# A transformer block on one core: where the upper-layer products and the joined weights are put in PSUM, which engine copies around a gelu, and when the statistics' steps run

## The chip, the core and the metric

The kernel runs on one core of a Trainium2 chip. The metric is the device time of one execution in microseconds. The kernel before takes 3782.93 us, the median of 3 runs (3781.73 to 3785.0).

## The reference

The input is 2 sequences of 1024 tokens with 128 features. Three parts follow each other: a stack of six layers, a global attention, and the same stack once more.

```python
x = x + 0.5 * ffn_stack(layernorm(x))       # 6 layers, below
x = x + attention(layernorm(x), Wq, Wk, Wv) # softmax over all 1024 keys
x = x + 0.5 * ffn_stack(layernorm(x))

# one layer of the stack
x = attn_layer(shift_tokens(x)) + x  # 16 heads of 64, l2-normed q and k, rotary, window of 32 tokens and the 32 before
x = ffn_layer(shift_tokens(x)) + x   # layernorm, W1 to 2 x 341, a * gelu(gate), W2
```

All data are fp32. `shift_tokens` moves half of the features by one token.

## The kernel before, in words

Every engine has its own program, written out by hand. The work of a stack is cut into 384 slots: 6 layers, 16 tiles of 128 tokens each, 4 groups of 4 heads each. In slot m each engine issues its steps of a software pipeline in the order in which `slot(h, m)` lists them, h being the stack (0 or 1). TensorE's part in a slot is:

- the query/key product of group m into one of two halves of `QK2` (L501 to L503; the trace calls the tensor b_qk),
- a segment in the bank b_pt: transposes of the probabilities (L534) of group m-14, and, in some slots, a transpose of the input (L514), one of XN (L519) or the second feed-forward product (L529, "down"),
- the transposes of the rotated queries and keys of group m-8 into the bank b_t, `TPS_` (L543), which ScalarE copies out as QT and KT (L734, L735),
- in odd slots the scores of the two groups m-11 and m-10 into the two halves of `S2`, b_s, opened by a mask product (L595, then L575); VectorE takes their maximum (L880) and ScalarE makes the exponentials (L743), all eight in the following even slot,
- the attention output of group m-15 (L614),
- the values product of group m-12 into b_v (L651), which ScalarE copies out (L727).

Two kinds of work come on top in some slots. The joined weights, value weights times output weights (L561, four slots of each layer, slots 10 to 13), are made in the half of `QK2` that the slot does not use, half of them before the values product and half after it, and VectorE copies them to WVO (L955) and writes a small cell GRS (L957) that lets the next query/key product go. The upper-layer products of the feed-forward part (L638 to L640, "up") go to the same half of `QK2`; they are made for a block of 4 tiles, that is 16 slots, in six slots of it. VectorE reads the first three into GS (L946); after ScalarE's gelu over GS (L796, with a table load before and after it) VectorE multiplies the other three into HT (L950).

The table `USUAL` says in which slot of a block (counted from its first slot) each step of the feed-forward part is issued; for the last three blocks of a stack there are other tables. Each stack has 24 blocks, so slot 46 of one block is slot 30 of the next. Before an upper product XN must be normed (statistics, RSTD, Newton steps on VectorE, XN on GpSimd at L414), transposed, and split by ScalarE into XNH (L791) and by GpSimd into XNL (L441). XTH (L779, ScalarE) and XTL (L437, GpSimd) are the same split of the attention input.

Before, an upper product waits for the readers of the bank in the slot before (`rotprod_done`: QKC, QKS on VectorE, L900 to L902), and the query/key product of the slot after it waits for VectorE's read (`fill_read`). Each engine carries out its instructions in order.

Of the kernel before, what the change touches and what calls it, by code (L numbers as in the profile page):

```python
# [15 lines left out]
P = 128  # L16
# [8 lines left out]
GH = 4  # L25
# [23 lines left out]
BLOCK_22 = dict(USUAL, up=(47, 48, 49, 51, 52, 53), down=(55, 56, 57, 58))  # L49
BLOCK_23 = dict(stats=(20, 24, 28, 32), rstd=(33,), newton=(33,), xn=(34, 34), xnT=(35, 36, 37, 38), xnh=(38,), xnl=(39,),  # L50
                up=(39, 40, 41, 43, 44, 45), gelu=(42,), down=(46, 47, 48, 49))
# [8 lines left out]
def slot_active(n):  # L60
    return 0 <= n < SLOTS

# [77 lines left out]
SEG, FILL = running(has_segment), running(has_fill)  # L140

# [16 lines left out]
def build(nc, x, wq, wk, wv, wqkv, wvt, qk_rows, qk_swap_rows, wo, ln_g, ln_b, w1, b1, w2,  # L158
          rope_cos, rope_sin, ident, masks, out):
    with ExitStack() as ctx:  # L160
# [97 lines left out]
        wvo_half = sem("wvo_half"); scores_half = sem("scores_half"); wvo_ready = sem("wvo_ready"); tab_ready = sem("tab_ready")  # L258
# [28 lines left out]
        def _(sp):  # L287
# [38 lines left out]
            def slot(h, m):  # L326
# [17 lines left out]
                if l is not None and h * LAYERS + l + 1 < ALL_LAYERS:  # L344
                    L = h * LAYERS + l
                    sp.wait_ge(wvo_ready, GROUPS * (L + 1))
                    load_wv(L + 1)
# [131 lines left out]
        def _(pe):  # L479
# [4 lines left out]
            def slot(h, m):  # L484
# [5 lines left out]
                if slot_active(n):  # L490
# [8 lines left out]
                    if m > FIRST and has_fill(h, m - 1):  # L499
                        pe.wait_ge(fill_read, FILL[h, m - 1])  # L500
# [45 lines left out]
                bank = QK2[:, (m + 1) % 2, :]  # L546

                def bank_free():
                    if slot_active(m - 1):
                        pe.wait_ge(rotprod_done, N(m - 1) + 1)  # L550
                    elif FILL[h, m] > 1:
                        pe.wait_ge(fill_read, FILL[h, m] - 1)
# [35 lines left out]
                if pair:  # L588
# [34 lines left out]
                if wi is not None:  # L623
                    bank_free()
                    if wi[1] == 0:
                        pe.wait_ge(wv_in, 32 * (h * LAYERS + wi[0] + 1))
                    joined(0).then_inc(wvo_half, 1)
                u = up_item(m)
# [506 lines left out]
```

## Time and profile before

| | |
|---|---|
| median of 3 runs | 3782.93 us |
| profiled execution, its own time | 3774.58 us |
| its span | 3772.8 us |
| mean granted TensorE clock | 0.983 |
| TensorE (PE) busy | 3438.2 us, 91% |
| VectorE (DVE) busy | 2933.2 us, 78% |
| ScalarE (ACT) busy | 2823.3 us, 75% |
| GpSimd (POOL) busy | 2369.5 us, 63% |

The profile names an engine, the line of the kernel, the operation and the tensors as output<-inputs. "PEld" is the load of weights into TensorE, which overlaps with matmuls. What stands in brackets or behind the bar as "idle before" is time in which the engine stood still just ahead of the instruction, with the instruction whose end released it. The granted clock is a share of full speed: 1.00 is 2.4 GHz, 0.50 is 1.2 GHz.

### The profile page before, as it was taken

How to read it: one execution, taken by the hardware profiler on the slowest of the kernel's cores; microseconds unless marked ns; L12 is line 12 of the kernel's file. 1: busy time of each engine (PE TensorE's matmuls, PEld its weight loads, DVE VectorE, ACT ScalarE, POOL GpSimd, SP SyncE). 2: the span in 40 equal slices, each digit the busy share in tenths (PEclk: the TensorE clock that was granted, in tenths of full speed). 3: DMA queues.
4: the chain of work that ended last, by engine and by line, in shares of the span. 5: the costliest groups of instructions: out<-in, count | busy, mean ns of one | idle time of the engine just before them, and what ended most of it. 6: DMA issues, size and time to landing. Idle time of an engine off the chain costs nothing.

```text
span 3772.8 us, 175219 instructions
## 1 busy us (share of the span) xinstructions
PE 3438.2 (91%) x72227; PEld 2589.7 (69%) x72227; DVE 2933.2 (78%) x8365; ACT 2823.3 (75%) x10178; POOL 2369.5 (63%) x3082
## 2 busy tenths in 40 slices
PE   5999999999999999999668999999999998998997
PEld 4776776776777777776446777777777776776775
DVE  6887887887887887886457887887887887887884
ACT  3887887887887887787226887787887887887884
POOL 5775775675675676674006765765765765775662
PEclk9999999999999999999889999999999999999998
DMA  3001001000100100100001001001001001000000
GB/s 84 17 14 27 16 11 31 18 12 21 28 10 20 28 14 20 27 13 8 3 5 38 10 17 30 13 16 28 17 16 28 16 17 27 17 16 10 10 11 16
DMA packets 167544, 73.28 MB, mean 19 GB/s; under 512 B 117720, under 2 KB 164320, under 8 KB 166752
## 3 DMA queue, kind: packets, MB, share of 16 engines
q1 hardware_dynamic: 166752, 62.07, 6.6%
q8 instruction: 577, 9.45, 1.0%
q14 instruction: 215, 1.76, 0.1%
HBM read 35.81 MB, written 1.05 MB: 10 GB/s over the span
## 4 chain that ended last, share of the span: by engine, by line
PE 43%; ACT 26%; issue 13%; POOL 10%; DVE 7%; DMA 0%; SPq 0%; POOLq 0%; DVEq 0%; ACTq 0%
ACT PR L743 13%; PE b_v L651 9%; PE b_out L614 5%; PE b_s L575 5%; POOL QKR L426 4%; PE b_t L543 3%; PE b_qk L501 3%; ACT SQ L752 3%; PE b_pt L529 3%; PE b_qk L638 2%; PE b_s L595 2%; ACT VR L727 2%; ACT GS L796 2%; PE b_qk L502 2%; PE b_qk L503 2%
## 5 line engine op out<-in xcount | busy, mean ns | idle before, releaser
L743 ACT ACTIVATE PR<-b_s,BIAS,RN 128x64 f32<-128x64 f32 x3072 | 1212.7, 426 | 58.7 <-DVE BIAS L884 46.7
L426 POOL TENSOR_TENSOR QKR<-QKC,QKS 128x512 f32<-128x512 f32 x768 | 982.0, 1279 | 14.3 <-DVE QKS L902 12.0
L727 ACT ACTIVATE VR<-b_v 128x512 f32<-128x512 f32 x768 | 479.7, 625 | 583.7 <-PE b_v L651 583.1
L651 PE MATMUL b_v<-WVO,XTF 128*32 128x128 f32 x24576 | 833.0, 275 | 4.0 <-ACT VR L727 3.5
L420 POOL TENSOR_TENSOR PR<-PR,RSUM 128x256 f32<-128x256 f32 x768 | 472.1, 615 | 474.5 <-DVE RSUM L964 474.0
L651 PEld LDWEIGHTS b_v<-WVO,XTF 128*32 128x32 f32 x24576 | 649.8, 110 | 129.5 <-issue 98.4
L743 ACT ACTIVATION_READ_ACCUMULATOR PR<-b_s,BIAS,RN 128x1 f32 x3072 | 700.1, 228 | 0.0
L437 POOL TENSOR_TENSOR XTL<-XTF,XTH 128x128 fp32r<-128x128 f32 x192 | 87.7, 457 | 841.4 <-ACT XTH L779 733.8
L900 DVE TENSOR_TENSOR QKC<-b_qk,TABC 128x512 f32<-128x512 f32 x768 | 527.3, 687 | 80.6 <-ACT SQ L752 57.1
L752 ACT ACTIVATE SQ<-b_qk 128x512 f32<-128x512 f32 x768 | 485.5, 632 | 75.6 <-PE b_qk L503 75.5
L931 DVE TENSOR_REDUCE SS<-SQ 128x8 f32<-128x512 f32 x768 | 517.6, 674 | 0.0
L614 PE MATMUL b_out<-VR,PT 128*32 128x128 f32 x12096 | 495.6, 279 | 0.0
L433 POOL TENSOR_TENSOR QKR<-QKR,RN 128x256 f32<-128x256 f32 x768 | 471.4, 614 | 0.0
L543 PE MATMUL b_t<-IDF,QKR 128*128 128x128 f32 x3072 | 463.5, 274 | 1.5 <-ACT KT L735 1.5
L501 PE MATMUL b_qk<-WQH,XTH 128*128 128x512 f32 x768 | 386.4, 503 | 84.9 <-DVE GRS L957 48.0
L880 DVE TENSOR_REDUCE b_s<-b_s 128x4 f32<-128x256 f32 x768 | 322.7, 420 | 106.5 <-PE b_s L575 104.9
L543 PEld LDWEIGHTS b_t<-IDF,QKR 128*128 128x128 f32 x3072 | 361.4, 141 | 4.5 <-issue 2.9
L614 PEld LDWEIGHTS b_out<-VR,PT 128*32 128x32 f32 x12096 | 289.1, 109 | 99.4 <-issue 64.6
L575 PE MATMUL b_s<-KT,QT 64*32 64x64 f32 x24576 | 350.3, 223 | 0.6 <-PE b_s L575 0.2
L734 ACT ACTIVATE QT<-b_t 128x256 f32<-128x256 f32 x768 | 317.6, 413 | 29.1 <-PE b_t L543 22.6
L575 PEld LDWEIGHTS b_s<-KT,QT 64*32 64x32 f32 x24576 | 225.8, 106 | 158.3 <-issue 157.0
L735 ACT ACTIVATE KT<-b_t 128x256 f32<-128x256 f32 x768 | 322.4, 420 | 0.0
(140 smaller groups left out, 6051.4 us busy)
## 6 DMA issues: line engine op xcount, KB each, us to landing
WQR<-wqkv SPq DMA_DIRECT2D x48, 256.0 KB, 3.1
XSA<-X SPq DMA_DIRECT2D x384, 32.0 KB
XSA<-X SPq DMA_DIRECT2D x384, 31.8 KB
WVT<-wvt SPq DMA_DIRECT2D x12, 512.0 KB, 4.5
WO<-wo SPq DMA_DIRECT2D x12, 512.0 KB, 5.5
XSA<-X SPq DMA_DIRECT2D x336, 0.2 KB
W<-w SPq DMA_DIRECT2D x12, 341.0 KB, 3.3
W<-w SPq DMA_DIRECT2D x12, 128.0 KB
```

The lines of the kernel that those rows point to most:

```text
L420: pool.tensor_tensor(pr, pr, RSUM[:, s % 4, :].unsqueeze(1).unsqueeze(3).to_broadcast([P, 2, GH, WIN]), ALU.mult).then_inc(probs_ready, 1)
L426: pool.tensor_tensor(QKR[:, n % QKR_RING, :], QKC[:, n % 2, :], QKS[:, n % 2, :], ALU.add).then_inc(rot_added, 1)
L501: mm(QK2[:, n % 2, :], XTH[:, T % 2, :], WQH[:, q % WQ_RING, :], start=True, stop=False)
L543: last = tr(TPS_[:, i * P:(i + 1) * P], QKR[:, s % QKR_RING, i * P:(i + 1) * P], IDF[:, :])
L575: return mm(S2[rows, s % 2, i * KEYS:(i + 1) * KEYS], QT[dims, s % 4, pr, rows], keys, start=False, stop=True, skip_group_check=True)
L614: last = mm(OUTP[rows, 0:P], PT[:, s % 2, blk, rows], VR[:, vt, g, vw * P:(vw + 1) * P], start=(g == 0 and blk == 0), stop=(g == GROUPS - ...
L651: last = mm(VPS[i * WIN:(i + 1) * WIN, w * P:(w + 1) * P], XTF[:, T % XTF_RING, w * WIN:(w + 1) * WIN], WVO[:, i, g, :], start=True, stop= ...
L727: A(VR[:, (s // GROUPS) % 2, s % GROUPS, :], VPS[:, :], ACT.Copy).then_inc(v_ready, 1)
L743: e = A(PR[:, s % 4, :, i, :], S2[:, s % 2, i * KEYS:(i + 1) * KEYS].rearrange("p (a b) -> p a b", a=2), ACT.Exp, bias=BIAS[:, s % 2, i:i ...
L752: A(SQ[:, n % 2, :], QK2[:, n % 2, :], ACT.Square).then_inc(squared, 1)
L900: dve.tensor_tensor(qc, raw, tab(TABC, 0, DH), ALU.mult)
L931: dve.tensor_reduce(SS[:, T % 2, g, :], SQ[:, n % 2, :].rearrange("p (h d) -> p h d", d=DH), AX.X, ALU.add).then_inc(summed, 1)
```

## The change

The upper-layer products are written to the halves of `S2`, at the very end of a slot, and in the usual blocks always in even slots (46, 48, 50, 52, 54, 56), so to the first half. They wait for the exponentials of the slot's first group, and the mask product of the next slot waits for VectorE's read. The joined weights are made in `TPS_`, the bank of the transposes; the first half of them waits until QT and KT of this slot are copied, and the transposes of the next slot wait for VectorE's copy. The values product stands between the two halves as before, and the upper product behind it. VectorE's reads of both move to the end of its slot, and the GRS write there goes. The query/key product loses its wait for these reads.

Around a gelu, which stays in slot 50, VectorE copies QT and KT in the slot after it and the values two slots after it, where ScalarE did. RSTD, the Newton steps and XN move from slots 34 to 37 to slots 36 to 38. In the last two blocks of a stack most steps are one to two slots earlier, and there the RSTD of the last block comes one slot behind the gelu of the block before; before it came one slot ahead of it.

```diff
-USUAL = dict(stats=(21, 25, 29, 33), rstd=(34,), newton=(35,), xn=(36, 37), xnT=(39, 40, 43, 44), xnh=(45,), xnl=(46,),
-             up=(47, 48, 49, 52, 53, 54), gelu=(50,), down=(58, 62, 66, 70))
+USUAL = dict(stats=(21, 25, 29, 33), rstd=(36,), newton=(37,), xn=(38, 38), xnT=(39, 40, 43, 44), xnh=(45,), xnl=(46,),
+             up=(46, 48, 50, 52, 54, 56), gelu=(50,), down=(58, 62, 66, 70))
-FIRST, END = -4, SLOTS + 34
+FIRST, END = -4, SLOTS + 32
...
+def bank_read(h, m):
+    return max((FILL[h, k] for k in range(FIRST, m) if k % 2 == m % 2 and up_item(k) is not None), default=0)
...
-                    if m > FIRST and has_fill(h, m - 1):
-                        pe.wait_ge(fill_read, FILL[h, m - 1])
                     mm(QK2[:, n % 2, :], XTH[:, T % 2, :], WQH[:, q % WQ_RING, :], start=True, stop=False)
...
+                    if wvo_item(m - 1) is not None:
+                        pe.wait_ge(fill_read, FILL[h, m - 1])
                     for i in range(4):
                         last = tr(TPS_[:, i * P:(i + 1) * P], QKR[:, s % QKR_RING, i * P:(i + 1) * P], IDF[:, :])
...
-                        last = mm(bank[:, i * P:(i + 1) * P], WVT[dims, q, :], WO[dims, q, :], start=True, stop=True, skip_group_check=True)
+                        last = mm(TPS_[:, i * P:(i + 1) * P], WVT[dims, q, :], WO[dims, q, :], start=True, stop=True, skip_group_check=True)
...
                     if s >= 2:
                         pe.wait_ge(exp_done, N(s))
+                    if up_item(m - 1) is not None:
+                        pe.wait_ge(fill_read, FILL[h, m - 1])
...
                 if wi is not None:
-                    bank_free()
+                    if slot_active(m - LAG_T):
+                        pe.wait_ge(qkT_ready, N(m - LAG_T) + 1)
...
                 u = up_item(m)
                 if u is not None:
-                    bank_free()
+                    pe.wait_ge(exp_done, N(min(m - LAG_EXP, SLOTS - 1)) + 1)
+                    if bank_read(h, m):
+                        pe.wait_ge(fill_read, bank_read(h, m))
...
-                    mm(bank, wh, XNH[:, :], start=True, stop=False)
+                    mm(S2[:, m % 2, :], wh, XNH[:, :], start=True, stop=False)
...
                 if s % 2 == 0:
-                    values(m)
+                    if not gelu_holds(m, 2):
+                        values(m)
...
                         values(m + 1)
                         squares(m + 1)
-                        queries_keys(m + 1)
...
+                s = m - LAG_VR
+                if slot_active(s) and gelu_holds(m, 2):
+                    dve.wait_ge(v_done, N(s) + 1)
+                    dve.tensor_copy(VR[:, (s // GROUPS) % 2, s % GROUPS, :], VPS[:, :]).then_inc(v_ready, 1)
...
+                s = m - LAG_T
+                if slot_active(s) and gelu_holds(m, 1):
...
+                    dve.tensor_copy(QT[:, s % 4, :, :], TPS_[:, 0:2 * P].rearrange("p (a b) -> p a b", a=2))
...
-                    dve.tensor_copy(WVO[:, :, g, :], QK2[:, (m + 1) % 2, :].rearrange("p (i c) -> p i c", i=GH)).then_inc(wvo_ready, 1)
-                    dve.wait_ge(wvo_ready, GROUPS * (h * LAYERS + l) + g + 1)
-                    dve.memset(GRS[:, 0, 1:2], 0.0).then_inc(fill_read, 1)
+                    dve.tensor_copy(WVO[:, :, g, :], TPS_[:, :].rearrange("p (i c) -> p i c", i=GH)).then_inc(fill_read, 1)
```

How the change moves instructions, at three places. TensorE, before, from the attention output of slot 47 of a block to its values product; the first upper-layer product is L638:

```order
L614 MATMUL b_out<-VR,PT 32x128 [waits x_tile,v_ready,pt_read]
L614 MATMUL b_out<-VR,PT 32x128 x6
L575 MATMUL b_s<-KT,QT 32x64 [waits scores_half]
L575 MATMUL b_s<-KT,QT 32x64 x15
L638 MATMUL b_qk<-XNH,W1H 128x512 [waits w1_ready,xn_low,rotprod_done]
L639 MATMUL b_qk<-XNL,W1H 128x512
L640 MATMUL b_qk<-XNH,W1L 128x512
L651 MATMUL b_v<-WVO,XTF 32x128 [waits v_ready]
```

TensorE, after, from the values product of slot 46 on (L642 is the values product, L658 to L660 the upper product, L509 to L511 the query/key product, L542 and L553 the transposes):

```order
L642 MATMUL b_v<-WVO,XTF 32x128 [waits v_ready]
L642 MATMUL b_v<-WVO,XTF 32x128 x15
L658 MATMUL b_s<-XNH,W1H 128x512 [waits xn_low,w1_ready,fill_read,exp_done]
L659 MATMUL b_s<-XNL,W1H 128x512
L660 MATMUL b_s<-XNH,W1L 128x512
L509 MATMUL b_qk<-WQH,XTH 128x512 [waits rotprod_done]
L510 MATMUL b_qk<-WQL,XTH 128x512
L511 MATMUL b_qk<-WQH,XTL 128x512
L542 MATMUL b_pt<-IDF,PR 128x128 [waits probs_ready,pt_read]
L542 MATMUL b_pt<-IDF,PR 128x128
```

The product that waits for XNL (`xn_low`) stood behind the scores of slot 47 and stands now ahead of all of slot 47.

ScalarE, before, from the values and squares of slot 51, which stand at the end of slot 50, through the gelu to the first exponentials of slot 52:

```order
L727 ACTIVATE VR<-b_v 128x512 [waits v_done]
L752 ACTIVATE SQ<-b_qk 128x512 [waits summed,qk_done]
L734 ACTIVATE QT<-b_t 128x256 [waits rotT_done]
L735 ACTIVATE KT<-b_t 128x2x128
L779 ACTIVATE XTH<-XTF 128x128 [waits xT_full]
L785 ACTIVATE LV<-MV,EPS 128x4 [waits stats_done]
L787 ACTIVATE RSTD<-LV 128x4 [waits rstd_log]
L796 ACT_TABLE_LOAD
L796 ACTIVATE GS<-GS 128x1536 [waits fill_read]
L797 ACT_TABLE_LOAD
L727 ACTIVATE VR<-b_v 128x512 [waits v_done]
L743 ACTIVATE PR,SUM<-b_s,BIAS,RN 128x2x32 [waits bias_ready]
L743 ACTIVATE PR,SUM<-b_s,BIAS,RN 128x2x32 x3
```

ScalarE, after, the same place (L734 is the copy of the values, L759 the squares, L786 XTH, L803 the gelu, L750 the exponentials):

```order
L734 ACTIVATE VR<-b_v 128x512 [waits v_done]
L759 ACTIVATE SQ<-b_qk 128x512 [waits summed,qk_done]
L786 ACTIVATE XTH<-XTF 128x128 [waits xT_full]
L803 ACT_TABLE_LOAD
L803 ACTIVATE GS<-GS 128x1536 [waits fill_read]
L804 ACT_TABLE_LOAD
L750 ACTIVATE PR,SUM<-b_s,BIAS,RN 128x2x32 [waits bias_ready]
L750 ACTIVATE PR,SUM<-b_s,BIAS,RN 128x2x32 x3
L741 ACTIVATE QT<-b_t 128x256 [waits rotT_done]
```

RSTD (L785, L787) no longer stands ahead of the gelu, QT and KT of slot 51 and the values of slot 52 have gone to VectorE.

VectorE, before, the read of the third upper-layer product in slot 49 (L946) and what stands around it:

```order
L902 TENSOR_TENSOR QKS<-b_qk,TABS 128x8x32
L908 COPY XTF<-b_pt 128x128 [waits pt_done]
L922 COPY PT<-b_pt 128x256
L931 TENSOR_REDUCE SS<-SQ 128x8
L946 TENSOR_SCALAR GS<-b_qk,B 128x512 [waits fill_done]
L964 RECIPROCAL RSUM<-SUM 128x4 [waits probs_ready,exp_done]
L981 BN_STATS ST<-XSA 128x6 [waits shift_f2,shift_f3]
L983 BN_AGGR MV<-ST 128x2 [waits stats_made]
```

VectorE, after, from the read of the third product at the end of slot 50 (L1005) through slot 51:

```order
L1005 TENSOR_SCALAR GS<-b_s,B 128x512 [waits fill_done]
L912 TENSOR_TENSOR QKC<-b_qk,TABC 128x512 [waits rot_added,squared]
L913 TENSOR_TENSOR QKS<-b_qk,TABS 128x8x32
L914 TENSOR_TENSOR QKS<-b_qk,TABS 128x8x32
L934 COPY PT<-b_pt 128x256 [waits pt_done]
L944 COPY QT<-b_t 128x256 [waits rotT_done]
L945 COPY KT<-b_t 128x2x128
L950 TENSOR_REDUCE SS<-SQ 128x8
L963 RECIPROCAL RSUM<-SUM 128x4 [waits probs_ready,exp_done]
```

The read was followed by RSUM (L964) and the statistics of its own slot and is now the last of its slot, and slot 51 has the copies QT and KT (L944, L945).

## Rows read from the trace of the kernel before

**Rows 1.** Groups of TensorE by line: busy us, mean ns, idle before, releasers.

```profile
L501 PE MATMUL b_qk<-WQH,XTH 128*128 128x512 f32 x768 | 386.4, 503 | 84.9 <-DVE GRS L957 48.0 <-DVE HT L950 16.3 <-DVE QKS L902 8.1
...
L638 PE MATMUL b_qk<-XNH,W1H 128*128 128x512 f32 x288 | 146.9, 510 | 96.9 <-DVE QKS L902 72.9 <-POOL XNL L441 8.3 <-DVE HT L950 7.0
L595 PE MATMUL b_s<-MASK,IDB 128*128 128x256 bf16 x768 | 146.6, 272 | 54.6 <-ACT PR L743 53.0
```

**Rows 2.** Stretches: us, busy time of each engine, granted clock, DMA share, GB/s.

```profile
1198.88:1223.87 24.99, 20.87 (x405) 16.26 (x402) 15.29 (x45) 14.81 (x53) 8.46 (x12) 1.00 0.07 18
1278.82:1294.37 15.55, 15.39 (x373) 12.19 (x369) 13.85 (x41) 13.66 (x52) 10.77 (x15) 1.00 0.11 30
1365.58:1420.91 55.33, 51.78 (x1118) 38.82 (x1114) 44.75 (x126) 44.32 (x158) 40.07 (x55) 1.00 0.05 10
```

**Rows 3.** Timeline, second to third slot with joined weights: start, us, instruction, idle before.

```profile
1210.61 0.69 DVE L955 COPY WVO<-b_qk 128x512 f32<-128x512 f32 x1 [2.88 <-PE b_qk L561]
...
1211.51 0.40 DVE L880 TENSOR_REDUCE b_s<-b_s 128x4 f32<-128x256 f32 x1
...
1211.58 0.47 PE L501 MATMUL b_qk<-WQH,XTH 128*128 128x512 f32 x1 [1.00 <-DVE GRS L957]
...
1212.14 0.40 ACT L743 ACTIVATE PR<-b_s,BIAS,RN 128x64 f32<-128x64 f32 x1 [1.54 <-DVE BIAS L884]
...
1213.95 0.40 ACT L735 ACTIVATE KT<-b_t 128x256 f32<-128x256 f32 x1
...
1213.97 0.71 PE L561 MATMUL b_qk<-WO,WVT 64*128 64x128 f32 x4
```

**Rows 4.** Timeline of slots 46 and 47 of a block.

```profile
1365.72 0.60 ACT L727 ACTIVATE VR<-b_v 128x512 f32<-128x512 f32 x1 [0.53 <-PE b_v L651]
...
1369.25 0.50 PE L501 MATMUL b_qk<-WQH,XTH 128*128 128x512 f32 x1
...
1370.45 0.34 ACT L779 ACTIVATE XTH<-XTF 128x128 fp32r<-128x128 f32 x1
...
1370.87 0.46 POOL L437 TENSOR_TENSOR XTL<-XTF,XTH 128x128 fp32r<-128x128 f32 x1 [2.17 <-PE b_t L543]
...
1371.28 1.28 POOL L441 TENSOR_TENSOR XNL<-XN,XNH 128x512 fp32r<-128x512 f32 x1
...
1372.66 0.47 PE L638 MATMUL b_qk<-XNH,W1H 128*128 128x512 f32 x1 [0.20 <-issue]
```

**Rows 5.** Timeline around a gelu, slots 51 to 53.

```profile
1393.09 1.48 ACT L796 ACTIVATE GS<-GS 128x1536 f32<-128x1536 f32 x1
...
1394.59 1.28 ACT L797 ACT_TABLE_LOAD   x1
...
1396.12 0.50 PE L638 MATMUL b_qk<-XNH,W1H 128*128 128x512 f32 x1 [1.48 <-DVE QKS L902]
...
1398.48 0.47 PE L501 MATMUL b_qk<-WQH,XTH 128*128 128x512 f32 x1 [0.39 <-DVE HT L950]
...
1400.75 0.38 PE L595 MATMUL b_s<-MASK,IDB 128*128 128x256 bf16 x2 [0.57 <-ACT PR L743]
```

**Rows 6.** Stretches, idle and dense, with the granted clock behind POOL's column.

```profile
1394.65:1396.12 1.47, 0.00 (x1) 0.00 (x1) 1.47 (x5) 1.46 (x2) 1.47 (x3) 1.00 0.00 0
1794.74:1797.81 3.07, 0.00 (x1) 0.03 (x1) 1.15 (x4) 3.01 (x4) 1.71 (x3) 0.74 0.01 3
...
1895.79:1898.37 2.58, 0.00 (x1) 0.03 (x1) 2.39 (x9) 0.00 (x0) 0.00 (x0) 1.00 0.00 0
1898.60:1905.43 6.83, 5.66 (x13) 2.96 (x12) 0.00 (x0) 1.08 (x2) 0.00 (x0) 0.50 0.01 2
1760.19:1764.52 4.33, 4.33 (x86) 2.42 (x86) 0.00 (x0) 0.89 (x3) 0.00 (x0) 0.50 0.01 4
1400.75:1403.30 2.55, 2.55 (x85) 1.55 (x85) 0.82 (x2) 1.73 (x6) 2.23 (x4) 1.00 0.02 6
3700.84:3704.25 3.41, 3.41 (x59) 2.09 (x60) 0.29 (x1) 0.07 (x1) 0.00 (x0) 0.50 0.02 5
```

More of the change, by code:

```diff
@@ L61, in slot_active, with gelu_holds @@
     return 0 <= n < SLOTS
+def gelu_holds(m, k):
+    return block_at(m - k, "gelu") is not None
 def tile_at(m, at, step):
@@ L627, in slot @@
                     joined(0).then_inc(wvo_half, 1)
+                s = m - LAG_V
+                if slot_active(s):
+                    l, T, g = s // LAYER, s // GROUPS, s % GROUPS
+                    if s >= 1:
+                        pe.wait_ge(v_ready, N(s))
+                    if s % LAYER < GROUPS:
+                        pe.wait_ge(fill_read, FILL[h, LAYER * l + WVO_AT + g])
+                    for w in range(WINS):
+                        for i in range(GH):
+                            last = mm(VPS[i * WIN:(i + 1) * WIN, w * P:(w + 1) * P], XTF[:, T % XTF_RING, w * WIN:(w + 1) * WIN], WVO[:, i, g, :],
+                                      start=True, stop=True, skip_group_check=True)
+                    last.then_inc(v_done, 1)
                 u = up_item(m)
                 if u is not None:
-                    bank_free()
+                    pe.wait_ge(exp_done, N(min(m - LAG_EXP, SLOTS - 1)) + 1)
+                    if bank_read(h, m):
+                        pe.wait_ge(fill_read, bank_read(h, m))
                     b, k, part = u
@@ L637, in slot @@
                     wh, wl = [w[:, part, k * P:(k + 1) * P] for w in (W1H, W1L)]
-                    mm(bank, wh, XNH[:, :], start=True, stop=False)
-                    mm(bank, wh, XNL[:, :], start=False, stop=False)
-                    mm(bank, wl, XNH[:, :], start=False, stop=True).then_inc(fill_done, 1)
-                s = m - LAG_V
-                if slot_active(s):
-                    l, T, g = s // LAYER, s // GROUPS, s % GROUPS
-                    if s >= 1:
-                        pe.wait_ge(v_ready, N(s))
-                    if s % LAYER < GROUPS:
-                        pe.wait_ge(wvo_ready, GROUPS * (h * LAYERS + l) + g + 1)
-                    for w in range(WINS):
-                        for i in range(GH):
-                            last = mm(VPS[i * WIN:(i + 1) * WIN, w * P:(w + 1) * P], XTF[:, T % XTF_RING, w * WIN:(w + 1) * WIN], WVO[:, i, g, :],
-                                      start=True, stop=True, skip_group_check=True)
-                    last.then_inc(v_done, 1)
+                    mm(S2[:, m % 2, :], wh, XNH[:, :], start=True, stop=False)
+                    mm(S2[:, m % 2, :], wh, XNL[:, :], start=False, stop=False)
+                    mm(S2[:, m % 2, :], wl, XNH[:, :], start=False, stop=True).then_inc(fill_done, 1)
                 if wi is not None:
@@ L754, in slot @@
                 s = m - LAG_EXP
-                held, holds = block_at(m - 1, "gelu") is not None, block_at(m, "gelu") is not None
+                held, holds = gelu_holds(m, 1), gelu_holds(m, 0)
                 if s % 2 == 0:
-                    values(m)
+                    if not gelu_holds(m, 2):
+                        values(m)
                     exponentials(s)
@@ L997, in slot @@
                     dve.scalar_tensor_tensor(r, lv, 1.5, r, ALU.add, ALU.mult).then_inc(rstd_ready, 1)
+                u = up_item(m)
+                if u is not None:
+                    b, k, part = u
+                    l = b // CT
+                    dve.wait_ge(fill_done, FILL[h, m])
+                    made, bias = S2[:, m % 2, :], B1[:, k, l, part:part + 1]
+                    if part:
+                        dve.tensor_scalar(GS[:, k, :], made, bias, None, ALU.add).then_inc(fill_read, 1)
+                    else:
+                        B = h * HBLOCKS + b
+                        dve.wait_ge(gelu_ready, B + 1)
+                        dve.scalar_tensor_tensor(HT[:, B % 2, k, :], made, bias, GS[:, k, :], ALU.add, ALU.mult).then_inc(fill_read, 1)
+                wi = wvo_item(m)
+                if wi is not None:
+                    l, g = wi
+                    dve.wait_ge(fill_done, FILL[h, m])
+                    dve.tensor_copy(WVO[:, :, g, :], TPS_[:, :].rearrange("p (i c) -> p i c", i=GH)).then_inc(fill_read, 1)
                 d = down_item(m)
```

35 lines of the change are left out of this document (8 added, 27 removed).

## The prediction

> **What bounds the kernel now.** I read the groups by line of TensorE first, then stretches of single slots, then the timeline around the places that the change touches. In the slots without extra work TensorE never stands still: four slots take 15.55 us and it is busy for 15.39 [rows 2]. There the kernel can only be as fast as its matmuls. The idle time hangs on three groups [rows 1]: the query/key product (84.9 us, of it 48.0 behind GRS, the small write after the copy of a joined weight, and 16.3 behind HT), the upper-layer product (96.9, of it 72.9 behind QKS, the readers of the shared bank) and the mask product that opens the scores (54.6, behind ScalarE's exponentials). In stretches: four slots with joined weights take 24.99 us with 20.87 busy, so 4.12 idle; the twelve slots in which a block's six upper-layer products lie take 55.33 with 51.78 busy, so 3.55 idle [rows 2]. With 12 layers and 44 blocks whose products lie beside other work that is 49 and 156 us.
>
> **Part 1, joined weights into the bank of the transposes.** Removed: the query/key product of the next slot no longer waits for the copy (1.00 us idle [rows 3]); in its stead the transposes wait for it, which come about 1.1 us later in TensorE's order, while the copy needs 0.69. That wait is hidden. Added: the first half of the products must wait until QT and KT have left the bank. In an odd slot ScalarE copies them early. In an even slot they come behind four exponentials. Before, the copy of the weights began at 1210.61 and KT was done at 1213.95 + 0.40 = 1214.35, 3.74 later; it now begins at about the start of the slot, while TensorE reaches the products 2.39 after its start, less a wait of 0.12 of its own (1211.58 to 1213.97) [rows 3]. So the third of the four slots waits 3.8 - 2.3 = 1.5 us, and the first, whose exponentials are not late, some 0.2. Bounds of what is left per layer: 0 (all four hidden, a gain of 4.1) and 4.1 (no gain). I take 1.7: a gain of 4.12 - 1.7 = 2.4, by 12 layers 29 us.
>
> **Part 2, upper-layer products at the end of even slots, in the score bank.** The six products stay, so TensorE's busy time does not change. What falls away are the waits for the shared bank: around a gelu 1.48 before the fourth product, 0.39 before the next query/key product and 0.57 before the scores [rows 5]. After the change ScalarE still loses two table loads of 1.28 and a gelu of 1.48, but VectorE takes the copies of the transposes one slot later and of the values two slots later, so that TensorE can run on. Worked through with these durations, the exponentials of slot 52 are done about 0.2 us after TensorE is ready for the product of that slot, and the second set before the mask product of slot 53; I leave 0.2 of idle time there. VectorE gets two copies of 256 columns (ScalarE needs 0.40 for one; I take the same) and one of 512 (0.69 [rows 3]) more per block, 1.5 us, ScalarE as much less. VectorE is busy for 44.75 of the 55.33 us [rows 2], so that fits; if that cover is gone, it costs up to 1.5 us a block, 66 us.
>
> A new wait comes in at the first product, which moves from the end of odd slot 47 to the end of even slot 46. It needs XNL, and XNL stands on GpSimd behind XTL, which needs XTH, which ScalarE makes after eight exponentials. The places of XNH and XNL are not moved. In the trace the last values product of slot 46 is followed by the next query/key product at 1369.25; XTH starts at 1370.45, XTL at 1370.87, XNL at 1371.28 and takes 1.28; the first upper-layer product starts at 1372.66 [rows 4]. Today the scores of slot 47 cover this. After the change TensorE stands before this product with the rest of slot 47 queued behind it: 1372.66 - 1369.25 = 3.41 us. This is nearly fixed, because ScalarE's chain starts with the copy that waits for the values product at the start of slot 46 (1365.72), so a faster TensorE moves both ends. VectorE, too, has its read of this product at the end of slot 46 and the rotation products of slot 47 behind it; that delay is caught up in the share of time that VectorE has free [rows 2]. Idle time per block after: 3.41 + 0.2 = 3.61 against 3.55: +0.06, by 44 blocks +3 us. Bounds: 0 idle if the wait were not there (-156), and 3.61 + 1.5 (+69).
>
> **Part 3, smaller edits.** In the ten layers that have both, slot 14 follows the last joined weight, so its exponentials start one copy (0.69) and a handshake later, and XNL with them: 10 x 0.75 = +7.5 us. The steps of the statistics two slots later put four XN operations in one slot of GpSimd; it still has idle time in these slots (40.07 of 55.33 busy [rows 2]), and the transposes that need XN are a slot away: 0, at most 0.5 a block. At the end of each half the chain of the last block now meets a gelu on ScalarE before its own RSTD (before: after it), 4 us later, but upper-layer products of the block before run beside it; between -2 and +8 us for both halves, I take +2.
>
> Sum with TensorE's clock as it is: -29 + 3 + 7.5 + 2 = -16.5 us. The profiled execution took 3774.6 us, the median of the runs shown is 3782.9, that is 8.3 more; so 3758 in a profiled execution, 3766 as a median.
>
> **TensorE's clock.** The wait is of another length than those of today. Idle stretches of 1.47 us, which stand in every block, leave the granted clock at 1.00. The idle stretch of 3.07 at the end of the first half and that of 2.58 in the global attention do not: the clock is at half (1.2 GHz instead of 2.4) from within the one and right after the other, for 6.83 us after the second [rows 6]. In a dense stretch it was at half for 3.41 us with TensorE busy all the time [rows 6]. The same instructions, from the mask product to the values product, took 4.33 us at half and 2.55 at full clock [rows 6], so each us at half clock loses 1 - 2.55/4.33 = 0.41 us. For 3.41 to 6.83 us at half that is 1.4 to 2.8 us for each wait; I take 2.1. I expect the fall at nine waits in ten, since 3.41 is longer than either example: 44 x 0.9 x 2.1 = 83 us. Bounds: 0 and 44 x 2.8 = 123.
>
> The Trainium skill says the same in its page "TensorE: Matmul & The Clock Gate", section "Why this matters for your kernels": long idle gaps between bursts of matmuls put the engine back to the half rate. By that rule the sum above is wrong for this change and the time goes up; without it, the time would be 3766. The trace agrees for the stretches of 3.07 and 2.58 us and has no such stretch in the blocks.
>
> **Forecast.** -16.5 + 83 = +66.5: 3841 in the profiled execution, 3849 as a median.
>
> **Rivals.**
> 1. The clock holds, since TensorE was fully busy right before and after the wait, unlike in the two examples. For it: no block of today shows a fall. Against it: the fall after only 2.58 us. Time: 3766, faster than before. It decides from the point where fewer than 16.5/92 = 18% of the waits (at 2.1 us each) lower the clock.
> 2. The wait for XNL does not stand in the way (it is met earlier, or TensorE arrives later). For it: nothing in the rows; only an earlier XTH could do it. Time: 3766 - 150 = 3616.
> 3. VectorE becomes late around the gelu: it stands in order behind three waits in slots 51 to 53, now holds the copies that free the bank of the transposes, and the Newton steps follow in slot 53. Price 1.5 us a block: 3849 + 66 = 3915; with a holding clock 3832.
> 4. The half clock stays longer than 6.83 us after each wait, as after the first half's end, where waits follow each other: 10 us would lose 4.1 each, 180 us in all: 3946. Against it: behind the wait TensorE is busy without a gap.
>
> **How the numbers follow.** Forecast 0.68, rival 1 0.14, rival 2 0.04, rival 3 0.08, rival 4 0.06. The forecast's own range is 3810 (3766 with 1.4 us at seven waits in ten) to 3895 (2.8 at all, and 6 more for part 3). The range for 8 in 10 reaches down to rival 1 and up to the forecast's end: 3764 to 3900. A measurement of this kernel can tell 0.2% from no change, 7.6 us. Faster: rivals 1 and 2, 0.18. Slower: the forecast and rivals 3 and 4, less a little for a mix in which gain and loss cancel, 0.77. The same: 0.05.
>
> **What the profile of the changed kernel would show.** Right: the first upper-layer product of a block idles some 3.4 us before it with XNL as releaser, about 150 us in its group; the granted clock, 0.983 over the whole, falls to about 0.95, with stretches at 0.5 behind these waits; the query/key product has no idle time behind the copy of the joined weights, and its group falls below 30 us; the second product of a slot with joined weights waits for KT in one slot of four. The waits of 1.48 and 0.57 at the gelu are gone. Wrong: a granted clock of 0.98 (rival 1); no idle time behind XNL (rival 2); idle time of TensorE behind QT, KT or VR of VectorE (rival 3).

## The result and the profile after

The changed kernel takes 3760.8 us (median of 4 runs, 3751.65 to 3761.9), the kernel before in the same series 3782.33 us (4 runs, 3781.29 to 3785.0). The ratio is 0.9937, 95% interval 0.9919 to 0.9954: it became 0.6% faster. Forecast were 3849 us and a slower kernel. The profiled execution of after took 3761.9 us with a span of 3760.1; the one of before had a span of 3772.8. The page of after begins with the span; its first table gives the busy time of each engine and its share of the span:

```profile
span 3760.1 us, 175183 instructions
...
PE 3410.8 (91%) x72227; PEld 2668.2 (71%) x72227; DVE 2867.8 (76%) x8449; ACT 2779.9 (74%) x10046; POOL 2373.4 (63%) x3082
```

TensorE is busy for 27.4 us less than before (3438.2) and idle for 3760.1 - 3410.8 = 349.3 us instead of 334.6, 14.7 more. So the kernel did not become faster by waiting less. That it is busy for less time is the more striking since its mean granted clock fell, from 0.983 to 0.963.

The groups of TensorE by line in after (busy us, mean ns, idle before, releasers) answer to [rows 1]:

```profile
L509 PE MATMUL b_qk<-WQH,XTH 128*128 128x512 f32 x768 | 368.9, 480 | 16.0 <-DVE QKS L914 9.3 <-POOL XTL L447 6.4 <-issue 0.3
...
L599 PE MATMUL b_s<-MASK,IDB 128*128 128x256 bf16 x768 | 153.5, 283 | 27.2 <-ACT PR L750 18.1 <-issue 8.2 <-DVE GS L1005 0.6
L658 PE MATMUL b_s<-XNH,W1H 128*128 128x512 f32 x288 | 149.3, 518 | 176.6 <-POOL XNL L451 143.9 <-ACT PR L750 21.4 <-issue 7.7
...
L563 PE MATMUL b_t<-WO,WVT 64*128 64x128 f32 x384 | 70.7, 306 | 20.9 <-ACT KT L742 20.7
```

L509 is L501 of before, L599 is L595, L658 is L638. The query/key product lost the wait behind the copy of the joined weights and the one behind HT (84.9 to 16.0), the mask product half of its wait (54.6 to 27.2), and the joined weights (L563) got one of 20.9 for KT, of it 17.5 in the third of the four slots and nearly all before the first half of the products. The upper-layer product went from 96.9 to 176.6: the waits for the shared bank are gone, and XNL has come in. The list of waits counts the one for XNL (us in total, times, longest):

```profile
PE b_s L658 <- POOL XNL L451: 143.9, 42, 4.0
```

The stretches answer to [rows 2]: four slots with joined weights, four without extra work, and the twelve slots 46 to 57 of a block; then the wait for XNL in that block, what follows it, and what follows that (columns as there, the granted clock behind POOL's):

```profile
1197.64:1219.90 22.26, 20.75 (x406) 16.24 (x402) 14.59 (x43) 14.74 (x53) 11.65 (x15) 1.00 0.08 20
1275.75:1291.32 15.57, 15.39 (x374) 12.21 (x370) 14.13 (x43) 13.68 (x52) 11.84 (x15) 1.00 0.11 29
1361.18:1416.64 55.46, 51.31 (x1118) 40.82 (x1114) 43.17 (x127) 43.16 (x155) 39.67 (x55) 0.97 0.05 10
1364.92:1368.40 3.48, 0.00 (x0) 0.03 (x1) 0.00 (x0) 1.96 (x10) 1.93 (x3) 1.00 0.10 22
1368.50:1371.91 3.41, 3.41 (x11) 2.73 (x12) 1.98 (x5) 0.60 (x1) 3.27 (x4) 0.51 0.10 20
1371.95:1375.00 3.05, 3.05 (x116) 2.25 (x115) 1.97 (x7) 0.74 (x3) 1.97 (x3) 1.00 0.00 0
```

The slots with joined weights lost 2.73 us (24.99 to 22.26), the quiet ones nothing. The twelve slots of a block took as long as before (55.33 to 55.46), though TensorE now stands still for 3.48 us at one place and works at half clock for 3.41 us behind it. Something there must have become shorter. The timeline of slot 46 (start, us, instruction, idle before) shows the wait and its chain, to be held against [rows 4]:

```profile
1363.86 1.06 PE L642 MATMUL b_v<-WVO,XTF 128*32 128x128 f32 x32
...
1366.06 0.34 ACT L786 ACTIVATE XTH<-XTF 128x128 fp32r<-128x128 f32 x1
...
1366.47 0.46 POOL L447 TENSOR_TENSOR XTL<-XTF,XTH 128x128 fp32r<-128x128 f32 x1 [2.16 <-ACT XTH L786]
1366.89 1.26 POOL L451 TENSOR_TENSOR XNL<-XN,XNH 128x512 fp32r<-128x512 f32 x1
...
1368.40 0.64 PE L658 MATMUL b_s<-XNH,W1H 128*128 128x512 f32 x1 [3.49 <-POOL XNL L451]
```

XTH behind the exponentials, XTL behind XTH, XNL behind XTL, as forecast. And around the gelu, against [rows 5]:

```profile
1390.22 1.49 ACT L803 ACTIVATE GS<-GS 128x1536 f32<-128x1536 f32 x1
1391.72 1.28 ACT L804 ACT_TABLE_LOAD   x1
1392.03 0.68 DVE L897 COPY VR<-b_v 128x512 f32<-128x512 f32 x1
...
1394.73 0.50 PE L658 MATMUL b_s<-XNH,W1H 128*128 128x512 f32 x1 [0.46 <-ACT PR L750]
...
1397.36 0.38 PE L599 MATMUL b_s<-MASK,IDB 128*128 128x256 bf16 x2 [0.21 <-issue]
```

VectorE copies the values while ScalarE loads its table. Of 1.48 + 0.39 + 0.57 us are left 0.46 + 0.21. The first is there because the bank of the scores is free only when the exponentials have read it; for the second the profile names no releaser.

### The profile page after: what moved, and what is told of

It is laid out like the page before. It is cut to its first block, busy times and chain, and to the rows that moved or that the text cites. A ratio compares the mean times of both kernels' runs of the same rounds, so it can differ in the third digit from the quotient of the medians.

```text
span 3760.1 us, 175183 instructions
## 1 busy us (share of the span) xinstructions
PE 3410.8 (91%) x72227; PEld 2668.2 (71%) x72227; DVE 2867.8 (76%) x8449; ACT 2779.9 (74%) x10046; POOL 2373.4 (63%) x3082
## 4 chain that ended last, share of the span: by engine, by line
POOL 42%; issue 32%; PE 18%; ACT 5%; DVE 2%; DMA 0%; POOLq 0%; SPq 0%; DVEq 0%; ACTq 0%
POOL QKR L436 19%; POOL QKR L443 9%; POOL PR L430 6%; PE b_v L642 3%; POOL XN L424 2%; ACT PR L750 2%; PE b_out L618 2%; PE b_t L553 2%; POOL XNL L451 1%; PE b_s L577 1%; PE b_qk L509 1%; PE b_pt L537 1%; PE b_s L658 1%; POOL WQH L405 1%; PE b_qk L510 1%
## 5 line engine op out<-in xcount | busy, mean ns | idle before, releaser
L750 ACT ACTIVATE PR<-b_s,BIAS,RN 128x64 f32<-128x64 f32 x3072 | 1212.3, 424 | 35.6 <-DVE BIAS L891 35.0
L642 PE MATMUL b_v<-WVO,XTF 128*32 128x128 f32 x24576 | 838.8, 275 | 8.4 <-issue 6.8
L734 ACT ACTIVATE VR<-b_v 128x512 f32<-128x512 f32 x724 | 448.3, 619 | 490.2 <-PE b_v L642 490.2
L642 PEld LDWEIGHTS b_v<-WVO,XTF 128*32 128x32 f32 x24576 | 666.6, 110 | 50.6 <-issue 10.4
L750 ACT ACTIVATION_READ_ACCUMULATOR PR<-b_s,BIAS,RN 128x1 f32 x3072 | 691.3, 225 | 0.0
L759 ACT ACTIVATE SQ<-b_qk 128x512 f32<-128x512 f32 x768 | 480.4, 626 | 207.5 <-PE b_qk L511 207.4
L553 PE MATMUL b_t<-IDF,QKR 128*128 128x128 f32 x3072 | 478.0, 280 | 0.1
L509 PE MATMUL b_qk<-WQH,XTH 128*128 128x512 f32 x768 | 368.9, 480 | 16.0 <-DVE QKS L914 9.3
L553 PEld LDWEIGHTS b_t<-IDF,QKR 128*128 128x128 f32 x3072 | 375.3, 145 | 3.6 <-issue 3.1
L1005 DVE TENSOR_SCALAR GS<-b_s,B 128x512 f32<-128x512 f32 x144 | 108.1, 750 | 322.7 <-PE b_s L660 322.7
L741 ACT ACTIVATE QT<-b_t 128x256 f32<-128x256 f32 x724 | 294.2, 406 | 43.7 <-PE b_t L553 35.7
```

Of the source, the lines that this page charges most:

```text
L642: last = mm(VPS[i * WIN:(i + 1) * WIN, w * P:(w + 1) * P], XTF[:, T % XTF_RING, w * WIN:(w + 1) * WIN], WVO[:, i, g, :], start=True, stop= ...
L734: A(VR[:, (s // GROUPS) % 2, s % GROUPS, :], VPS[:, :], ACT.Copy).then_inc(v_ready, 1)
L750: e = A(PR[:, s % 4, :, i, :], S2[:, s % 2, i * KEYS:(i + 1) * KEYS].rearrange("p (a b) -> p a b", a=2), ACT.Exp, bias=BIAS[:, s % 2, i:i ...
L759: A(SQ[:, n % 2, :], QK2[:, n % 2, :], ACT.Square).then_inc(squared, 1)
```

## The experiments

Two questions were open. Which part of the missing 88 us (3849 less 3761) is a clock that fell less often or for less time than forecast, and which is something else? And is the price of the wait for XNL as worked out? The theory was: the wait and the clock cost what they should within some 20 us, and the rest is that an upper-layer product takes less time at its new place. The rival: the clock hardly falls. A second one: the gain came from the waits alone. The kernel before took 3782.33 us beside the changed one, 3777.99 beside the first four kernels below and 3775.51 beside the last four, so a difference between kernels of different series is uncertain by 2 to 7 us. The ratios are against the kernel before of the same series.

**The clock by itself.** TensorE repeats the first upper-layer product 13 times before it waits for XNL. The output stays the same, since the last pass starts the sum anew.

```
                     if k == 0 and part == 1:
-                        pe.wait_ge(xn_low, B + 1)
...
+                        pe.wait_ge(xn_high, B + 1)
+                        for _i in range(13):
+                            mm(S2[:, m % 2, :], wh, XNH[:, :], start=True, stop=True)
+                        pe.wait_ge(xn_low, B + 1)
```

> The changed kernel, in which TensorE fills the wait for XNL: it repeats the first matmul of the first upper-layer product (W1H with XNH, restarting the same PSUM bank each time) 13 times, about 3 us, ahead of its wait for XNL. The wait itself stays. Theory A (the 3.4 us wait lowers the granted clock, 144 us of busy time at half clock, 0.41 us lost in each): no stretches at 0.5 behind the waits, granted clock back from 0.963 to about 0.98, time 3761 - 59 = 3702 us (3690 to 3715). Rival B (the time is lost to the wait alone, the clock costs nothing): 3761 us as the changed kernel.

Measured: 3714.93 us, ratio to before 0.9832 (0.9814 to 0.9849), mean granted clock 0.983. The timeline of TensorE in slot 46 and, in the fence behind it, the stretch of these repeats:

```profile
1336.33 1.06 PE L642 MATMUL b_v<-WVO,XTF 128*32 128x128 f32 x32
1337.32 3.26 PE L659 MATMUL b_s<-XNH,W1H 128*128 128x512 f32 x13
1340.70 0.50 PE L661 MATMUL b_s<-XNH,W1H 128*128 128x512 f32 x1
```

```profile
1336.50:1339.90 3.40, 3.40 (x46) 2.78 (x36) 0.52 (x3) 2.85 (x12) 1.25 (x3) 1.00 0.08 18
1340.50:1343.50 3.00, 2.87 (x47) 2.22 (x46) 1.79 (x4) 1.03 (x3) 3.00 (x4) 1.00 0.10 20
```

The wait is as long as before, only filled, and the clock stays at 1.00 behind it. The kernel gained 46 us over after (43.8 by the spans). Between the first and the last query/key product of both halves it gained 58.3 us (3403.5 to 3345.2); at the ends of the halves the repeats cost 13. So the fallen clock costs 58 us, and matmuls that compute nothing new made a kernel faster. The rival that the clock hardly falls is out: in after, half-clock stretches stand in or behind 35 of the 42 waits.

**The wait by itself.** GpSimd makes XNL first of all in slot 46.

```
# GpSimd's slot, ahead of its division of the probabilities
+                b = block_at(m, "xnl")
+                if b is not None:
+                    pool.wait_ge(xn_high, h * HBLOCKS + b + 1)
+                    pool.tensor_tensor(XNL[:, :], XN..., XNH[:, :], ALU.subtract).then_inc(xn_low, 1)
                 s = m - LAG_PR
...
# and the same four lines removed behind XTL
```

> The changed kernel, with XNL taken out of its place behind XTL on GpSimd and put first in GpSimd's slot 46; nothing else. The theory (this order alone makes the wait): the wait of 3.4 to 4.0 us at the first upper-layer product goes in 42 blocks, about 147 us, and the half clock with it, 59 us: 3761 - 206 = 3555 us (3545 to 3580), PE idle before L658 under 30 us in all. Rival (GpSimd is nearly late elsewhere, since the chain that ended last lies on GpSimd for 42% of the span, so PR and QKR come later by 1.3 us and TensorE waits for them): 3600 us or more, with idle time before the transposes of PR or QKR.

Measured: 3547.03 us, ratio 0.9381 (0.9358 to 0.9404), clock 0.981. Its groups of TensorE:

```profile
L599 PE MATMUL b_s<-MASK,IDB 128*128 128x256 bf16 x768 | 146.5, 272 | 26.0 <-ACT PR L750 17.3 <-issue 7.8 <-DVE GS L1005 0.6
L658 PE MATMUL b_s<-XNH,W1H 128*128 128x512 f32 x288 | 146.1, 507 | 26.1 <-ACT PR L750 20.8 <-DVE HT L1009 2.5 <-POOL XNL L429 1.6
```

The idle time before the product falls from 176.6 to 26.1, and against after TensorE is idle for 153.8 us less and busy for 59.3 us less. The second number is the clock again, read another way than in the experiment before: the same instructions, the same order on TensorE. One moved operation of GpSimd is worth 214 us (213.1 by the spans).

**The joined weights alone**, put into the kernel before:

```
# TensorE, slot with joined weights
-                        last = mm(bank[:, i * P:(i + 1) * P], WVT[dims, q, :], WO[dims, q, :], ...)
+                        last = mm(TPS_[:, i * P:(i + 1) * P], WVT[dims, q, :], WO[dims, q, :], ...)
...
-                    bank_free()
+                    if slot_active(m - LAG_T):
+                        pe.wait_ge(qkT_ready, N(m - LAG_T) + 1)
...
# VectorE: the copy to WVO at the end of the slot, from TPS_; the write to GRS behind it gone
```

> The kernel before with one part of the change alone: the joined weights go to the bank of the transposes, and VectorE's copy to the end of its slot, without the GRS write. The theory (4.1 us of idle time per layer are replaced by 1.5 to 1.7): 3782 - 30 = 3752 us (3747 to 3756). Rival (the wait for QT and KT takes the place of the whole wait): 3782 us.

Measured: 3749.94 us, ratio 0.9924 (0.9909 to 0.9939), 28 us less than before. Its groups:

```profile
L501 PE MATMUL b_qk<-WQH,XTH 128*128 128x512 f32 x768 | 386.7, 503 | 42.9 <-DVE HT L953 16.3 <-DVE QKS L905 11.8 <-POOL XTL L437 7.0
...
L563 PE MATMUL b_t<-WO,WVT 64*128 64x128 f32 x384 | 70.0, 304 | 20.8 <-ACT KT L738 20.5
```

The 48.0 us behind GRS are gone, and 20.5 for KT came in. This term of the sum was right in place and size.

**The place of the products within the slot.** The kernel with early XNL, with the upper-layer product ahead of the values product instead of behind it; slots and bank stay the new ones.

```
# TensorE, end of a slot
+                u = up_item(m)
+                if u is not None:
+                    ... the three products into S2 ...
                 s = m - LAG_V
                 if slot_active(s):
                     ... the values product ...
-                u = up_item(m)
-                if u is not None:
-                    ... the three products into S2 ...
```

> The kernel of e2 with the upper-layer products ahead of the values product of the same slot, where they stood before, but still in the score bank and in the same slots. Theory (a full-width product between two groups of narrow matmuls costs more on TensorE than one next to the full-width query/key product: about 1.03 against 0.70 us in an even slot): time from start to start of these groups up by 0.33 us, 6 products in 46 blocks, 90 us more than e2, and on top idle time for the exponentials, which are waited for 1 us earlier (up to 0.4 us for each product and about 1 us for the fourth: 40 to 100 us), together 3690 to 3750 us. Rival (the place among its neighbours costs nothing): the same step of 0.9 for a product in either place, and a time above e2 by the idle time alone.

Measured: 3658.69 us, ratio 0.9687 (0.967 to 0.9704), clock 0.982: 112 us more than with the product behind the values. Forecast were 3690 to 3750, so the expectation was 31 us or more too high. Its groups of TensorE:

```profile
L599 PE MATMUL b_s<-MASK,IDB 128*128 128x256 bf16 x768 | 146.6, 272 | 15.5 <-ACT PR L749 15.3
L645 PE MATMUL b_s<-XNH,W1H 128*128 128x512 f32 x288 | 145.8, 506 | 77.1 <-ACT PR L749 64.9 <-DVE HT L1008 2.5 <-DVE GS L1004 1.1
```

TensorE is idle for 37.6 us more (233.1 against 195.5), since the product comes earlier and waits longer for the exponentials; that was forecast as 40 to 100, and 90 for the busy time. And it is busy for 73.6 us more (3425.1 against 3351.5) at the same clock and with the same instructions. Where these sit, the timelines of TensorE in slot 54 of a block show, none of them with idle time. Before:

```profile
1406.52 0.65 PE L614 MATMUL b_out<-VR,PT 128*32 128x128 f32 x16
1407.10 0.50 PE L638 MATMUL b_qk<-XNH,W1H 128*128 128x512 f32 x1
...
1407.67 0.40 PE L640 MATMUL b_qk<-XNH,W1L 128*128 128x512 f32 x1
1407.99 1.08 PE L651 MATMUL b_v<-WVO,XTF 128*32 128x128 f32 x32
1409.00 0.50 PE L501 MATMUL b_qk<-WQH,XTH 128*128 128x512 f32 x1
1409.34 0.40 PE L502 MATMUL b_qk<-WQL,XTH 128*128 128x512 f32 x1
1409.58 0.39 PE L503 MATMUL b_qk<-WQH,XTL 128*128 128x512 f32 x1
```

After:

```profile
1402.24 0.64 PE L618 MATMUL b_out<-VR,PT 128*32 128x128 f32 x16
1402.70 1.06 PE L642 MATMUL b_v<-WVO,XTF 128*32 128x128 f32 x32
1403.69 0.50 PE L658 MATMUL b_s<-XNH,W1H 128*128 128x512 f32 x1
...
1404.49 0.39 PE L509 MATMUL b_qk<-WQH,XTH 128*128 128x512 f32 x1
1404.72 0.40 PE L510 MATMUL b_qk<-WQL,XTH 128*128 128x512 f32 x1
1404.95 0.39 PE L511 MATMUL b_qk<-WQH,XTL 128*128 128x512 f32 x1
```

And with the product ahead of the values again:

```profile
1362.01 0.65 PE L618 MATMUL b_out<-VR,PT 128*32 128x128 f32 x16
1362.58 0.50 PE L645 MATMUL b_s<-XNH,W1H 128*128 128x512 f32 x1
...
1365.05 0.39 PE L511 MATMUL b_qk<-WQH,XTL 128*128 128x512 f32 x1
```

From the start of the output product (its tiles are 128*32, as those of the values) to the start of the third query/key product it is 3.06 us before, 2.71 after, and 3.04 with the old place. The steps from start to start say where. After a group of narrow tiles the first full-width product keeps TensorE for 0.34 (1409.00 to the next at 1409.34), after another full-width one for 0.23 (1404.49 to 1404.72). The change back costs as much: 0.32 from the last upper product to the values before. And the output product takes 0.58 when a full-width one follows, 0.46 when the values do. Before, TensorE went narrow, full, narrow, full; after, narrow, narrow, full, full. In the medians over the blocks that is 0.33 us for each product in an even slot and 0.20 for one that used to stand in an odd slot, where fewer such changes fall away. From before to after this makes 3 x 0.33 + 3 x 0.20 = 1.6 us a block, 70 us over 44 blocks. In this experiment all six products stand in even slots in both kernels, so the steps would give 6 x 0.33 x 44 = 87 us, against 73.6 measured; the 14 between are not placed.

The loads of the weights, which run beside the matmuls, show one thing more at this seam. The first line is of before and the second of after:

```profile
1409.00 0.19 PEld L501 LDWEIGHTS b_qk<-WQH,XTH 128*128 128x128 f32 x1 [0.20 <-issue]
...
1404.25 0.19 PEld L509 LDWEIGHTS b_qk<-WQH,XTH 128*128 128x128 f32 x1
```

Behind full-width products the weights of the next one are loaded 0.24 us before its matmul starts (1404.25 and 1404.49). Behind narrow ones the load starts only with the matmul (1409.00 and 1409.00). In after this is so at each of the 636 changes from 128*32 to 128*128 that have no idle time and full clock: the load leads by 2 ns in the median, and by 108 between two 128*128 matmuls. Whether the late load is the whole cost of the change, no run separates.

**The copies on VectorE.** The kernel with early XNL, with the copies around the gelu back on ScalarE:

```
-                    if not gelu_holds(m, 2):
-                        values(m)
+                    values(m)
...
                         squares(m + 1)
+                        queries_keys(m + 1)
# and VectorE's copies of QT, KT and VR around a gelu removed
```

> The kernel of e2 with the copies around a gelu back on ScalarE: QT and KT of slot 51 ahead of the gelu, the values of slot 52 behind it. Theory (these copies, 0.8 + 0.6 us, stand in the chain gelu, exponentials of slot 52, fourth upper-layer product): TensorE waits 1.2 to 1.4 us longer before that product in 44 blocks, 3547 + 55 = 3602 us (3590 to 3615). Rival (ScalarE had room for them once the shared bank was given up, and VectorE's copies bring nothing): 3547 us.

Measured: 3595.39 us, ratio 0.9523 (0.9507 to 0.954), 48 us more than without. The group of the values product:

```profile
L642 PE MATMUL b_v<-WVO,XTF 128*32 128x128 f32 x24576 | 838.5, 275 | 48.4 <-ACT VR L734 43.0 <-issue 5.3
```

TensorE waits 1 us a block until ScalarE has emptied the values' bank. The expectation had this wait before the fourth upper-layer product; its group idles for 26.0 us as without the edit (26.1), so the time was right and the place was not. So VectorE's copies pay, and VectorE (81% busy in the kernel with early XNL) can bear them.

**The steps of the statistics.** The same kernel, with these steps two slots earlier again: `rstd=(34,), newton=(35,), xn=(36, 37)` for `rstd=(36,), newton=(37,), xn=(38, 38)`.

> The kernel of e2 with RSTD, the Newton steps and XN back in slots 34 to 37. Theory (RSTD stands again ahead of the gelu on ScalarE, 0.6 us, and the Newton steps, 1 to 1.9 us, in slot 51 of VectorE ahead of the maximum and of the copy of the values that free TensorE in slot 52): 0.6 to 1.6 us more idle time in 44 blocks, 3575 to 3615 us. Rival (the place of the statistics is free, since both engines have idle time): 3547 us within 5.

Measured: 3560.78 us, ratio 0.9429 (0.9414 to 0.9444), 14 us more. The expectation was 28 to 68 more, so I had oversized it. The group of the values product shows where it is:

```profile
L642 PE MATMUL b_v<-WVO,XTF 128*32 128x128 f32 x24576 | 837.6, 275 | 24.5 <-DVE VR L897 15.3 <-issue 7.6 <-ACT VR L734 1.4
```

VectorE's copy of the values comes late when the Newton steps stand ahead of it. So the two edits seem to belong together, the later steps avoiding a cost that the copies brought. No run has the early steps without the copies, so this is argued.

**How early must XNL be?** It stands just ahead of XTL instead of at the slot's start, so that it no longer waits for XTH.

```
+                    pool.wait_ge(xn_high, h * HBLOCKS + b + 1)
+                    pool.tensor_tensor(XNL[:, :], XN..., XNH[:, :], ALU.subtract).then_inc(xn_low, 1)
                 T = xT_tile(m - 1)
                 if T is not None:
                     pool.wait_ge(xT_high, ...)
```

> The changed kernel with XNL just ahead of XTL in the same slot of GpSimd, no more. The first upper-layer product then waits 0.6 to 1.0 us for XNL. Theory (the clock falls behind a wait of 3.4 us and not behind this short one): no half clock in the slots, 3547 + 42 x 0.8 = 3581 us (3572 to 3592). Rival (any wait at this place lowers the clock): 59 us more, 3640 us.

Measured: 3551.76 us, ratio 0.9405 (0.9391 to 0.9419), clock 0.983; its group of the product:

```profile
L658 PE MATMUL b_s<-XNH,W1H 128*128 128x512 f32 x288 | 146.1, 507 | 37.3 <-ACT PR L750 21.0 <-POOL XNL L447 9.7 <-issue 2.9
```

The wait was meant to be 0.8 us in each of 42 blocks, with a time of 3572 to 3592. It became 9.7 us in all, so the expectation missed and the run says less than hoped about short waits; it says that the whole price lay in XNL's place behind XTL, which stands behind ScalarE. Being first in the slot or merely ahead of that wait makes 5 us, no more than the series differ by.

**What joined weights still wait for.** The kernel with early XNL, and in the slots with joined weights ScalarE copies QT and KT ahead of the exponentials:

```
+                    if wvo_item(m) is not None:
+                        queries_keys(m)
                     exponentials(s)
-                    queries_keys(m)
+                    if wvo_item(m) is None:
+                        queries_keys(m)
```

> The kernel of e2 in which ScalarE, in slots with joined weights, copies QT and KT ahead of the exponentials. Theory (the wait of 1.5 us in the third of these slots is for KT behind four late exponentials): the wait of TensorE before L563 (20.9 us in all in e2) falls below 6 us, 3547 - 15 = 3532 us (3527 to 3538). Rival (the exponentials come later in turn and the next mask product waits for them): 3547 us.

Measured: 3526.23 us, ratio 0.934 (0.9326 to 0.9354), the fastest of all, 6.6% under the kernel before. The group of the joined weights:

```profile
L563 PE MATMUL b_t<-WO,WVT 64*128 64x128 f32 x384 | 70.8, 306 | 6.7 <-ACT KT L742 6.5
```

Its idle time is 14.2 us less than the 20.9 of the kernel with early XNL; below 6 was expected, and 3527 to 3538 for the time. The run is 21 us faster. Between the profiled executions TensorE is idle for 11.6 us less (183.9 against 195.5) and busy for 9.2 less with the same instructions; the second I can't place.

## Why the prediction was wrong

The kernels form a chain from before to after. For each link, span and busy time of TensorE are those of the pages; idle is the difference:

| link | busy | idle | together | forecast |
|---|---|---|---|---|
| before, to joined weights alone | -5.1 | -20.0 | -25.1 | -29 |
| to new slots, bank, copies, statistics, ends, with early XNL, product ahead of the values | -8.0 | -81.5 | -89.5 | with the next line |
| to the product behind the values | -73.6 | -37.6 | -111.2 | -145 for both lines |
| to late XNL, that is after | +59.3 | +153.8 | +213.1 | +157.5 wait, +83 clock |
| sum | -27.4 | +14.7 | -12.7 | +66.5 |

So 79 us of the 88 are in this table: 82 for busy time that fell where none was forecast (74 of it by the place of the products) and 24 for the clock, less 26 for other idle time that was struck out too freely. The joined weights and the wait for XNL missed by 4 each, one way and the other. The other 9 are the step from the profiled execution to the median: +8.3 was assumed, and in after the profiled execution took 1.1 us more than the median.

**The step that failed** is the first sentence of part 2: "The six products stay, so TensorE's busy time does not change." It put this term at nothing. The diff moves the three matmuls of a product behind the values, next to the query/key products, and TensorE's busy time falls by 74 us (experiment on the place: busy time at the same clock, and 3.06 against 2.71 us in the slot). The trace of before had it in its steps from start to start (0.34 and 0.32 us beside narrow tiles, 0.24 between full-width ones), and the prediction did not read them. With this term alone the forecast would have been 3849 - 74 = 3775.

**The clock: right mechanism, oversized.** The sum had 83 us (nine waits in ten, 2.1 us each). Measured are 58 and 59, by filling the wait and by removing it. The clock fell in or behind 35 of 42 waits, not quite nine in ten. Of the 37 half-clock stretches in the slots 27 lasted 3.41 us and 10 lasted 6.83; two of the short ones stand at no wait. A fall cost 59 / 35 = 1.7 us, between the lower bound of 1.4 and the 2.1 that I had taken, and over 42 waits that is 1.4 for each, where 0.9 x 2.1 = 1.9 was in the sum. Part of it is that some falls begin within the wait, so that TensorE is idle for 16 of the 160 us at half clock. The rate of 0.41 held: 144 busy us in these stretches lose 59. The Trainium skill's rule in its page "TensorE: Matmul & The Clock Gate", section "Why this matters for your kernels", that long gaps between bursts of matmuls bring the half rate back, was borne out in direction by the runs with and without the wait (0.963 against 0.981 and 0.983); it did not decide the sign of the whole, as the time went down.

**The new wait: right.** Forecast were 3.41 us in slot 46 behind XNL, some 150 us in all with 7.5 more for slot 14. The group shows 143.9 us, and removing it took 153.8 us of idle time away.

**The other idle time: too much of it struck out.** I left 0.2 us a block, 9 us in all. In the kernel with early XNL the upper-layer product still idles for 26.1 and the mask product for 26.0, mostly behind exponentials: the product now lies in the bank that these read. At the gelu of the block shown it is 0.46 and 0.21. In all, idle time over the two middle links fell by 119 us and not by 147.

**The joined weights: right.** -29 forecast, -25 in the profiled executions and -28 in the medians; L563 waits 20.9 us for KT where 1.7 x 12 = 20.4 was worked out, most of it in the third of the four slots.

**The smaller edits.** The statistics at nothing: moving them later avoids 14 us of a cost that, as argued above, the copies on VectorE brought, so as an edit within the whole it would be nothing. The ends: +2 forecast, but the stretches outside the first and last query/key product of the halves became 10.8 us shorter (338.2 to 327.5). The joined weights alone leave 335.8 there, so it comes with the moved products; the last block's now stand one or two slots earlier, which is argued from the tables of slots and was not run by itself.

**The rivals.** Rival 1 had 3766, close to the result, but by a clock that holds, and that did not happen: its number is right for a reason it did not have. Rival 2 (no wait) did not happen in after; its 3616 can be held against the kernel with early XNL, 3547, and most of the 69 us between is the same missing term. Rival 3 did not come: in the slots of after TensorE has no wait behind VectorE's copies of QT, KT or VR. Rival 4 did not come either: no half-clock stretch behind a wait is longer than 6.83 us.

The waits and the clock were entered nearly in full, and the term against them as zero. I had called busy time constant in a change that is, to half, a new order of matmuls.

## What to carry to other kernels

Price a matmul by the step from start to start with its two neighbours, not by its group's mean duration: a full-width product between groups of narrow tiles cost 0.33 us more here than beside another full-width one. When instructions move on TensorE, follow what they need back through the in-order queues of the other engines: one vector operation that stood behind the wrong neighbour on GpSimd hid 214 us, of them 59 by the clock. A wait that can't be removed can be filled with repeated matmuls if the clock falls behind it, and that was worth 46 us here.

## What the runs showed of the hardware that I had not expected

- The change between 128*32 tiles and full 128*128 ones takes about 0.1 us each way on a TensorE that never idles (0.34 against 0.23 for the first wide product, 0.32 against 0.23 for the last one before the narrow group, 0.58 against 0.46 for the narrow group ahead of a wide one). The busy time of the page contains this, so it looks like work. The trace shows with it that the first weights behind a change are loaded only as their matmul starts.
- A gap of 3.4 to 4.0 us in otherwise dense work brought the clock to half in or behind 35 of 42 gaps, mostly for 3.41 us, and it rose again while TensorE was busy without a gap. With that gap filled by 13 repeats the clock stayed at full; apart from the start of the second half, one half-clock stretch was left between the first and the last query/key product of a half.
- Why the fall fails to come behind 7 of the 42, and lasts 6.83 us behind others, the runs do not tell.
